# Starting the stores of the first product's blocks from ScalarE's queue instead of SyncE's

**Trace summary.** The page is one execution under the profiler, slowest core; times in us unless marked ns, Lnnn a source line. Parts: engine busy times, 40 slices in busy tenths (PEclk is TensorE's granted clock), DMA queues, the critical chain, the costliest instruction groups (busy, mean ns, idle before and its releaser), DMA issues.

```text
span 2362.8 us, 31230 instructions; the slowest of 8 cores (2337.5 to 2362.8 us)
## 1 busy us (share of the span) xinstructions
PE 2132.7 (90%) x9615; PEld 949.8 (40%) x9664; DVE 1517.6 (64%) x2134; ACT 805.8 (34%) x1028; POOL 686.7 (29%) x502
## 2 busy tenths in 40 slices
PE   5788898889678889898979898989999999999998
PEld 2334343334233334343434343434444444444443
DVE  0477676777564876767676867556666666566664
ACT  1255555565444344443535443421101011010101
POOL 1374655647500321313030303011222212221221
PEclk9899999999899899999999999999999999999999
DMA  9556567675775354545636352873434343343432
GB/s 149 141 147 191 153 185 202 181 213 158 208 250 152 113 150 138 141 145 143 161 123 162 125 163 80 268 213 133 179 125 170 142 168 144 150 162 130 182 125 98
DMA packets 205810, 375.89 MB, mean 159 GB/s; under 512 B 75472, under 2 KB 143056, under 8 KB 197200
## 3 DMA queue, kind: packets, MB, share of 16 engines
q1 hardware_dynamic: 184816, 285.02, 37.1%
q0 software_dynamic: 12128, 55.32, 10.5%
q10 hardware_dynamic: 8704, 33.56, 3.6%
HBM read 222.86 MB, written 158.07 MB: 161 GB/s over the span
## 4 chain that ended last, share of the span: by engine, by line
PE 60%; DVE 12%; DMA 8%; issue 8%; POOL 7%; SPq 4%; ACT 1%; DVEq 0%; POOLq 0%; ACTq 0%; another core or an unknown queue 0%
PE ps L263 5%; POOL z L928 5%; PE ps L397 5%; PE ps L383 5%; PE ps L388 5%; PE ps L416 5%; PE ps L403 5%; PE ps L411 5%; PE ps L375 5%; SPq L1076 4%; PE ps L342 3%; DVE hqt L648 3%; PE ps L351 3%; PE ps L358 3%; DMA hqs<-hqt 3%
## 5 line engine op out<-in xcount | busy, mean ns | idle before, releaser
L993 POOL TENSOR_TENSOR r<-x1l,b2r 128x1024 f32<-128x1024 bf16 x64 | 169.7, 2673 | 705.4 <-DMA x1l<-x1s 583.0
L263 PE MATMUL ps<-wo,z 128*128 128x512 bf16 x940 | 215.8, 383 | 62.3 <-POOL z L928 32.2
L928 POOL TENSOR_TENSOR z<-zt,xd 128x512 bf16<-128x512 f32 x128 | 171.5, 1355 | 273.9 <-DVE zt L540 265.2
L275 PE MATMUL ps<-xb,wg 128*128 128x512 bf16 x938 | 224.5, 382 | 7.9 <-ACT sg L799 6.8
L872 ACT ACTIVATE rsd<-mv,c_eps 128x2 f32<-128x2 f32 x32 | 9.5, 295 | 607.2 <-DVE mv L704 607.2
L342 PE MATMUL ps<-raw,w1w 128*128 128x512 f16 x512 | 139.6, 397 | 71.6 <-DVE hqt L656 71.6
L866 ACT ACTIVATE snc<-ps,b1o 128x512 f32<-128x512 f32 x128 | 87.9, 687 | 266.5 <-PE ps L358 266.5
L263 PEld LDWEIGHTS ps<-wo,z 128*128 128x128 bf16 x960 | 91.6, 98 | 186.5 <-issue 85.0
L644 DVE TENSOR_TENSOR hqt<-ps,snb 128x512 f16<-128x512 f32 x128 | 88.2, 689 | 114.3 <-PE ps L342 114.3
L481 DVE TENSOR_TENSOR r<-ps,xt 128x512 f32<-128x512 f32 x128 | 86.3, 684 | 104.0 <-PE ps L263 54.4
L648 DVE TENSOR_SCALAR hqt<-hqt 128x2048 f16<-128x2048 f16 x128 | 135.3, 1057 | 26.1 <-DVE hqt L644 22.6
(11 more groups left out here) (156 smaller groups left out, 3702.4 us busy)
## 6 DMA issues: line engine op xcount, KB each, us to landing
hqs<-hqt SPq DMA_DIRECT2D x128, 512.0 KB, 3.3
hr<-hqs SPq DMA_DIRECT2D x32, 2048.0 KB, 8.5
xt<-xtm SPq DMA_DIRECT2D x64, 512.0 KB, 5.4
out_d<-r ACTq DMA_DIRECT2D x32, 1024.0 KB, 4.0
xb<-xfm POOLq DMA_DIRECT2D x16, 1024.0 KB, 9.7
w1f<-w_d SPq DMA_DIRECT2D x16, 1024.0 KB, 5.9
x1s<-x1st SPq DMA_DIRECT2D x64, 256.0 KB, 5.2
xqs<-t SPq DMA_DIRECT2D x64, 256.0 KB, 5.2
```

The source lines that it names most:

```text
L263: mm = E.matmul(ps[2 + (16 * u + 8 + j) % 3][:, :], zz[:, k, (j // 2) * 128:(j // 2 + 1) * 128], wo[:, k, (j % 2) * 512:(j % 2 + 1) * 512] ...
L275: mm = E.matmul(ps[5 + i % 3][:, :], wg[:, k, e * 128:(e + 1) * 128], x[:, k, :], start=(k == 0), stop=(k == DC - 1))
L928: E.tensor_tensor(out=zz[:, e, :], in0=zt[i % 2][:], in1=xd[i % 4][:], op=ALU.add).then_inc(sem["zp"], 1)
L993: E.tensor_tensor(out=r2[n % 3][:, blk, :], in0=x1l[:, blk, :], in1=b2r[:], op=ALU.add).then_inc(sem["xi"], 1)
```

**Old kernel.**

| what | value |
|---|---|
| median of 3 runs | 2372.1 us (2363.86 to 2663.13) |
| time of the profiled execution | 2364.32 us |
| its span, slowest core | 2362.8 us (cores: 2337.5 to 2362.8) |
| TensorE busy | 2132.7 us, 90% |
| VectorE busy | 1517.6 us, 64% |
| ScalarE busy | 805.8 us, 34% |
| first product, 682 to 1572 us | TensorE busy 794.15 of 890 us |
| a stretch of it without a stall, 1342 to 1384 us | TensorE busy 42.00 of 42 us, granted clock 1.00 |
| store `hqs<-hqt` | 128 times 512 KB, 3.3 us median to landing |
| issue of one store on SyncE | 0.36 us median |

**Task.**

```python
def fixed_quant(x, width, frac_width):
    scale = jnp.float32(2.0 ** frac_width)
    imax = jnp.float32(2 ** (width - 1) - 1)
    imin = jnp.float32(-2 ** (width - 1))
    return jnp.clip(jnp.round(x * scale), imin, imax) / scale
...
xq, wq = fixed_quant(x, 8, 4), fixed_quant(w, 8, 6)   # both linears
h = relu(fixed_quant(linear(x, w1, b1), 8, 4))        # 1024 -> 4096
out = linear(h, w2, b2)                               # 4096 -> 1024
...
x = _layernorm(x + mixer(x))
x = _layernorm(x + out)
```

**Modification.** ScalarE gets the `dma_start` of each block's store at the end of its loop's next pass, behind the wait for VectorE's last operation on that block (`hqv`). SyncE keeps the wait and loses the store. Size, addresses, order of the stores and the semaphores that they raise stay as they are.

```diff
                     E.activation(out=snc[:], in_=ps[n % 2][:, :], func=AF.Identity,
                                  bias=b1o[:, 16 + g:17 + g]).then_inc(sem["sc"], 1)
+                if n >= 1:
+
+                    s0 = (n - 1) // NG
+                    E.wait_ge(sem["hqv"], n)
+                    E.dma_start(out=hqs[4 * s0:4 * s0 + 4, :, g0, :].rearrange("q p c -> p q c"),
+                                in_=hqt[(n - 1) % 3].rearrange("p q a c -> p q (a c)")
+                                ).then_inc(sem[f"d_hq{(n - 1) % 3}"], 16)
...
             for n in range(NB + 1):
                 s, g = n // NG, n % NG
                 if n >= 1:
-                    s0, g0 = (n - 1) // NG, (n - 1) % NG
                     E.wait_ge(sem["hqv"], n)
-                    E.dma_start(out=hqs[4 * s0:4 * s0 + 4, :, g0, :].rearrange("q p c -> p q c"),
-                                in_=hqt[(n - 1) % 3].rearrange("p q a c -> p q (a c)")
-                                ).then_inc(sem[f"d_hq{(n - 1) % 3}"], 16)
```

**Effect.** Change in run time: +0.72%.

The changed kernel is slower by a little: 2395.6 us median against 2379.76 us, each over 17 runs, ratio 1.0072 with a 95% interval of 1.0047 to 1.0097, which is 11 to 23 us (a second, slower state of the chip, in which one die's clock is lower, is left out of the ratio). The profiled execution took 2395.6 us, its slowest core spans 2394.1 us.

What follows compares the result with a forecast made beforehand. TensorE sets the pace in the first product, 6.05 us a block, and only its roughly 96 us of idling can change. Minus 24 plus 26 us is about no change: 2372 us, range 2346 to 2402.

Steps and rivals of the forecast that it cites:

- 24 us given back: First product: stores no longer behind SyncE's transposing loads; about 20 us from seven pairs, perhaps 4 us at last group's head.
- 26 us lost: ScalarE's next copy held until VectorE's stretched clip or shift is done, delaying TensorE; 26 us in the sum, from 22 to 29.
- 22 to 29 us: Cost of ScalarE's wait in the first product: about 22 stretched cases of 3.4 us, each costing 1.0 to 1.3 us.
- the stretched clips as the only condition: ScalarE's wait costs where VectorE's clip or shift is stretched; in plain blocks the 128 issues cost almost nothing.
- later starts at full speed: At a stretched clip, TensorE's L336 moves behind the held copy and L342 begins some 1.3 us later.
- about 20 us for seven pairs of transposing loads: Stores due while SyncE is held 13.52 us by a pair start late; moving them gives back about 20 us.
- one stall of 2.84 us: Behind one transposing pair, two runs of the same matmuls lie 8.89 us apart, 2.84 us over a plain block.
- 4 us more at the head of the last group: Loads at the last group's head delay a store as the pairs do; moving it gives back perhaps 4 us.

**Why the prediction was wrong.**

The forecast was no change, 2372 us, from two sums that nearly cancel: 24 us given back because the stores no longer stand behind other transfers in SyncE's order, and 26 us lost because ScalarE waits for VectorE's shift ahead of its next copy. The kernel became 17 us slower. The loss came out about right, in part by luck; the gain of 24 us did not come.

A pass is one block; the 8 groups, counted from 0, have 16 passes each, counted from 0. What a pass takes over the plain 6.04 us is read from ScalarE's last copy of each block, in the mean of the 8 cores of one profiled execution of each kernel.

**The main cause is the wait in ScalarE's program order.** With that wait alone added to the kernel before, and the stores left where they were, the kernel took 2393.19 us against 2369.28 us, 1.0% more (0.69 to 1.31%). With the wait and the store moved one step back, behind ScalarE's next copy, the kernel took 2359.91 us, 0.5% less than before. A pass of the changed kernel in which VectorE's clip lasted 4.04 us shows the way of it: ScalarE idled 4.95 us until the shift behind the clip was done, and TensorE idled 4.03 us for ScalarE's copy, where the kernel before, at the same place, had one more run of matmuls to do first and then idled 1.90 us.

**The size of the loss.** The forecast had 22 to 29 us, as 1.0 to 1.3 us at each of about 22 stretched clips or shifts; passes 10 to 15 of the first seven groups, where nearly all of them lie, grew by 22.2 us. The traces have 22 clips and shifts of over 1.5 us a core, before and after, but not that price at each. In groups 1 to 6, pass 11 grew by 3.7 us each, some three times the price, and pass 12 shrank by 1.3 us; in such a pass 12 TensorE had waited 5.67 us for VectorE before the change already. That the sum fits all the same is luck. Two more things in its reasoning were off. First, it took the stretched clips as the only condition. When the sums that stretch them were moved from GpSimd to VectorE, the kernel with ScalarE's stores was still 24 us slower than its twin with SyncE's (2325.57 against 2301.67 us): VectorE's lateness through its own work was enough. Before, VectorE could be late and catch up while ScalarE went on; the wait ties the two. Second, it took the loss for later starts at full speed. From the first to the last block TensorE's idle time rose by 9.6 us (85.6 to 95.2 us) and its busy time, for the same matmuls, by 9.5 us (797.1 to 806.6 us). At the first stretched clip of one group a wait of 1.90 us after some work became one wait of 4.03 us, and behind that wait the granted clock was 0.50 for a few microseconds, the 1.2 GHz level, and 1.00, the 2.4 GHz level, before and after it.

**The step that failed is the gain.** The forecast gave back about 20 us for seven pairs of transposing loads, by taking one stall of 2.84 us behind one pair seven times, and 4 us more at the head of the last group. In groups 1 to 6 the passes behind the pairs (6 to 9) held 13.7 us over plain blocks before and 13.4 us after: on balance nothing came back. With plain loads in place of the transposing ones, and the stores left with SyncE, those passes fell to 2.2 us, so the pairs did cost 11.5 us there; but with the stores on ScalarE's queue, behind its next copy, 14.4 us stayed.

The idle times of TensorE in these passes, in the mean of the 8 cores, tell what happened. The stall that the forecast described did go: TensorE's wait for VectorE's last sum fell from 5.4 us to nothing with the store behind the copy. Another took its place. ScalarE's last copy of a block stands behind a conversion of second-product weights, which waits for a store of GpSimd's (`w2s`); TensorE's wait for that copy rose from 2.4 to 9.0 us. In one such pass ScalarE waited 4.03 us for GpSimd's store, and TensorE 2.42 us for ScalarE. The forecast put this at nothing. That it grew with the move fits transfers that hinder one another: a pair held SyncE's queue for 12.3 us in the mean before and 12.7 us with the wait alone, but for 14.7 us in the changed kernel and 15.1 us with the store behind the copy. A store from another engine's queue is begun on time and can still land late: with plain loads, one that was begun 0.1 us behind two of them was waited for 11.9 us later. That the moved stores make GpSimd's store late was not tested alone.

The Trainium skill, in "DMA: Bandwidth & Descriptors", section "Issuing engines are not separate DMA queues", says that transfers started by several engines run on the same 16 DMA engines and interleave, and that starting them elsewhere only saves the sequencer's time. The trace agrees: the pairs were held longer, as said, and the median landing of the 128 stores went from 3.3 to 3.7 us with the move.

At the head of the last group the forecast had 4 us to win; the kernel before lost only 0.6 us there, and the changed one 3.3 us. The one real gain had not been forecast: 5.5 us in the first group's passes 6 to 9, where SyncE stores the last rows of the first stage between the blocks. Eight kernels were traced in all, with changes to the wait, the sums and the loads: the four that store from SyncE's queue lose 5.5 to 6.0 us there, the four that store from ScalarE's 0.3 to 0.6. That it is SyncE's waits for those rows that delayed the block's store follows from its program order and was not tested alone.

So 22.2 us of loss and 2.7 us in the last group stand against 5.8 us of gain (5.5 in the first group, 0.3 behind the pairs), 19.1 us for the stage, where the forecast had 26 against 24.

**What to carry to other kernels.**

An issue is cheap where the engine has slack, but the wait in front of it stands in that engine's order: put it behind the next piece of work that others wait for, here one copy later, which turned 0.7% of loss into 0.5% of gain. Before giving a stall back to a moved transfer, see whether it is late because it starts late or because it lands late, and what else is waited for at the same time; another queue mends the late start alone. And one stall times the number of places is no sum: the passes of all groups, read the same way, would have shown 13.7 us for six pairs, where 2.84 us each makes 17.

**What the runs showed of the hardware that was not expected.**

TensorE's clock made a wait of 4.03 us (1339.35 to 1343.38 in the changed kernel's trace) cost more than 4.03 us. The stretches before, behind and after that wait (length; busy us and count of each engine; granted clock of TensorE, share of DMA, GB/s):

```profile
1334.00:1338.00 4.00, 4.00 (x20) 1.86 (x19) 3.62 (x8) 1.37 (x2) 2.41 (x2) 1.00 0.34 131
1343.40:1348.00 4.60, 4.60 (x11) 1.56 (x12) 2.75 (x5) 2.14 (x3) 2.22 (x1) 0.50 0.23 80
1350.00:1352.00 2.00, 2.00 (x11) 0.84 (x9) 1.89 (x2) 0.54 (x1) 2.00 (x1) 1.00 0.00 0
```

At the 1.2 GHz level four matmuls took 1.86 us and at the 2.4 GHz level 1.03 us. In the kernel before, the idle 1.90 us of the same place was followed by matmuls at 1.03 us; a wait of 5.67 us one block later was followed by 1.86 us there too. These are single places and give no limit: with the sums on VectorE and ScalarE's stores, a wait of 2.09 us was followed by a granted clock of 0.52 as well (977.0 to 980.5 us of that trace).

VectorE's clip took 4.04 us in place of 0.69 while a GpSimd sum of 4.05 us ran. The Trainium skill, in "SBUF — State Buffer", section "SBUF: two separate sides", says that the two engines share a pair of ports, and that an instruction which takes the pair holds it to its end. The trace agrees: the clip that began 0.56 us after the sum ended 0.55 us after it. With the sums on VectorE itself, where a sum took 1.2 us, the kernel before became 3.0% faster.
